# One unit's orders loaded in two parts, and the last pair's stores shared by two queues

## The chip, the cores and the metric

The kernel runs on 8 cores of one Trainium2 chip; each core works on 4 of 32 sequences and exchanges nothing with the others. The time of a run is the device time of the slowest core, in microseconds (us).

## What is computed

A tokenizer, one layer of gated delta attention and a gated feed-forward net. Only the tokenizer and its link to the layer matter here:

```python
coeff = jax.lax.complex(xi[..., 0], xi[..., 1]) * sqrt_eig        # 32 x 256 (l) x 257 (m)
x = jnp.einsum('nlm,mlk->nkm', coeff, pct)                        # sums over l, one 256 x 256 table per order m
u = jnp.fft.irfft(x, n=512, axis=-1, norm='forward')              # 32 x 256 (k) x 512
h = u + attention(layernorm(u))                                   # over the 256 rows k of a sequence
h = h + ffn(layernorm(h))
```

The tables `pct` are 257 x 256 x 256 values in float32, 64 MB, and every core reads all of them.

## The kernel before, in words

**The Legendre sums.** The 256 rows k are cut into two blocks of 128. Each block is summed in 32 steps (words `L` of `ORDER`), 64 in all; a step takes a table of 1 MB (8 orders m) from a ring of three buffers, `T_RING`, and 32 matmuls on TensorE sum it into a PSUM bank (`Legendre.sum`, L238). Two steps make a pair. ScalarE copies its bank into one of two stage buffers (`Legendre.copy`, L246), and four DMAs of 16 KB, one for each group of partitions, store it to a DRAM tensor `z` (`Legendre.store`, L256). A pair fills 8 of the 128 rows of its block in `z`, in order, and a later load puts these rows on 128 partitions. A pair's copy waits until the stores of the pair two before it have landed.

**Who stores.** SyncE issues the tables (`Legendre.load`, L215) and, behind table 2p + 4, the stores of pair p. The last two pairs of a block are stored by ScalarE right behind its copy (`copier_stores`).

**Units.** A unit is two sequences and one block: units 0 and 1 are block 0, units 2 and 3 block 1. The word `z.u` is one DMA on ScalarE's queue (`load_z`, L811): it reads the unit's part of `z`, 512 KB, onto 128 partitions, which are the orders. Units 0, 2 and 3 read into `z_tok`, unit 1 into `w_tok1`. The words `dft0.u` and `dft1.u` transform the orders on TensorE (L564), ScalarE copies half of each result (L844), VectorE joins them, `nx.u` normalizes (L1076) and `xt.u` transposes on TensorE (L574). Then follow the projections (L529) and the attention.

**The order of the work.** `ORDER` is written by hand, one list of words for all five engines; each engine walks the list and does its share of each word, so words of the attention of block 0 stand between the steps of block 1. `a` is a piece of attention weights: GpSimd loads 256 KB into a ring of four (`load_piece`, L1365), ScalarE copies it (L819), VectorE computes the rest (L1029), and then GpSimd loads the piece four places on. `m` is a piece of feed-forward weights (L826 and others). Around the switch of blocks the list reads `L a L a a a z.0 a dft0.0 a dft1.0 nx.0 L m a L xt.0`: step 30, a4, step 31, a5 to a7, the load of unit 0, a8, the transform with a9 in its middle, step 32 and so on.

**The switch.** SyncE does not issue table 32 before unit 0's orders have landed:

```python
        for s in range(L_STEPS):
            if s == H_STEPS:
                sp.wait_ge(z_loaded[0], 16)
            lg.load(sp, s)
```

TensorE has nothing to sum in that time. It runs matmuls whose results nobody reads (`rehearse`, L548): 16 behind step 31, then it waits for the stores of block 0, then 26 more, and then it waits for the orders. At the end of block 1, `z.2` stands behind `ny.0`, `yt.0` and others; it waits until all copies and stores have landed (`legendre_over`) and until the norm of unit 1 has read `z_tok`.

Of the kernel before, what the change touches and what calls it, by code (L numbers as in the profile page):

```python
# [11 lines left out]
P = 128  # L12
# [30 lines left out]
GROUPS = 4  # L43
# [6 lines left out]
LEGENDRE_BANKS = (4, 5)  # L50
T_RING, S_RING = 3, 2
X_CUTS = [0, 32, 96, 176, ORDERS]

# [5 lines left out]
ORDER = """  # L59
L m L L setup m L m L L L m L L m m m L m L L m m L L L m m m L L L L m L m m L L L L m L L m L a L L m m a m L a a L a L a a a  # L60
z.0 a dft0.0 a dft1.0 nx.0 L m a L xt.0 a L k0.0 ba.0 L k1.0 L a z.1 sk.0 bb.0 q0.0 q1.0 a L decay.0 sq.0 L v0.0 L v1.0 L ss.0 L a
sv.0 kk.0 L a vt.0 norm.0 gk.0 qk.0 L gate1.0 t0.0 gq.0 L ct1.0 L tct1.0 lb.0 a dft0.1 ct2.0 L a tct2.0 a dft1.1 ct3.0 L nx.1 L
cr.0 gate0.0 tct3.0 xt.1 ct4.0 L k0.1 tct4.0 ba.1 L k1.1 ct5.0 bb.1 q0.1 tct5.0 L q1.1 sk.1 sq.1 L L v0.1 ct6.0 L decay.1 tct6.0
cr.1 v1.1 w0.0 w1.0 L a oa.0 o.0 L ss.1 og.0 L qk.1 kk.1 ot.0 norm.1 gq.1 L lb.1 gk.1 m L sv.1 h0.0 L L t0.1 h1.0 ln.0 m L vt.1
ct1.1 L ny.0 gate0.1 tct1.1 yt.0 ct2.1 z.2 m gate1.1 tct2.1 m dft0.2 dft1.2 ct3.1 tct3.1 F nx.2 ct4.1 tct4.1 xt.2 F ct5.1 ba.2
k0.2 k1.2 sk.2 tct5.1 bb.2 q0.2 q1.2 ct6.1 decay.2 tct6.1 v0.2 F v1.2 w0.1 w1.1 m o.1 kk.2 sq.2 oa.1 qk.2 sv.2 og.1 ss.2 m d
norm.2 z.3 gq.2 gk.2 gate0.2 F m lb.2 dft0.3 d ot.1 m vt.2 r.2 h0.1 d t0.2 m h1.1 ct1.2 F tct1.2 ln.1 dft1.3 gate1.2 ct2.2 F
# [66 lines left out]
def pair_of(u):  # L134
    return u % PAIRS
# [56 lines left out]
class Legendre:  # L192
# [56 lines left out]

    def store(self, eng, pair):  # L250
        eng.wait_ge(self.copied, pair + 1)
        half, n = divmod(pair, H_PAIRS)
        for g in range(GROUPS):
            rows = self.stage[pair % S_RING][g * GROUP:g * GROUP + R, :].rearrange("r (x k) -> r x k", x=2)
            dst = self.z[half, sl(2 * GROUPS * n + 2 * g, 2)].rearrange("x r k -> r x k")
            eng.dma_start(dst, rows).then_inc(self.stored[pair % S_RING], 16)  # L256


    def copier_stores(self, pair):
        return pair % H_PAIRS >= H_PAIRS - 2  # L260

# [77 lines left out]
def sequence(nc, sb, sem, banks, sems, t, lg, k_of, h_of, w_of, xin, eig, x, sqrt_eig, w_all, const_srcs, z, out):  # L339
# [61 lines left out]
    def xt_pair(buf, u):  # L401
        return buf[:, :, pair_of(u) * T:(pair_of(u) + 1) * T]

    def h_tile(u, j):
        return h_of[u][:, j, :]
# [87 lines left out]
    def sync_program(sp):  # L493
        sp.dma_start(eig[:, :, :], sqrt_eig).then_inc(x_loaded, 16)
        sp.dma_start(xin[:, :, :, :], x).then_inc(x_loaded, 16)
        lg.load_last(sp)

        pair = 0
        for s in range(L_STEPS):
            if s == H_STEPS:  # L500
                sp.wait_ge(z_loaded[0], 16)
            lg.load(sp, s)
            if s == T_RING - 1:
                for dst, src in const_srcs:
                    sp.dma_start(dst[:], src).then_inc(const_loaded, 16)
            if s >= T_RING and (s - T_RING) % 2:
                if not lg.copier_stores(pair):
                    lg.store(sp, pair)
                pair += 1
        for pair in range(pair, L_PAIRS):  # L510
            if not lg.copier_stores(pair):
                lg.store(sp, pair)
        for stage, r in SCHEDULE:
            if stage == "out":
                for j in range(TT):
                    job_emptied(sp, f"down{j}", r)
                    sp.dma_start(out[TT * pair_of(r) + j, sl(block_of(r) * P, P), :], h_tile(r, j)).then_inc(stored, 16)
        sp.wait_ge(stored, 16 * TT * UNITS)

    def tensor_program(pe):  # L520
# [29 lines left out]
        def dft(i, u):  # L550
# [3 lines left out]
            if u == 0 and i == 0:  # L554
                bank_free(pe, job, u)
                rehearse(bank(job, u), 16)
                lg.wait_stored(pe, H_PAIRS)
                rehearse(bank(job, u), 26)
            pe.wait_ge(z_loaded[pair_of(u)], 16 * (block_of(u) + 1))
            bank_free(pe, job, u)  # L560
# [230 lines left out]
    def scalar_program(act):  # L791
# [6 lines left out]
        def legendre(s):  # L798
            if s % 2:
                lg.copy(act, s // 2)  # L800
                if lg.copier_stores(s // 2):
                    lg.store(act, s // 2)

        def load_z(u):
            if block_of(u):
                job_filled(act, "norm", u - 1)
                legendre_over(act)
            else:
                lg.wait_stored(act, H_PAIRS)
            at = sl(pair_of(u) * R // PAIRS, R // PAIRS)  # L810
            act.dma_start(z_in(u), z[block_of(u), :, at, :].rearrange("x r k -> x (r k)")).then_inc(z_loaded[pair_of(u)], 16)  # L811

# [153 lines left out]
        def hid_high(f, r):  # L966
# [3 lines left out]

        one = dict(setup=setup, L=legendre, z=load_z, a=attention_piece, m=piece, dft0=lambda u: dft(0, u), dft1=lambda u: dft(1, u),
                   xt=xt, sk=lambda u: swish("k", u), sq=lambda u: swish("q", u), sv=lambda u: swish("v", u), ss=squares, ba=ba_job,
# [483 lines left out]
```

## Time and profile before

| | us |
|---|---|
| median of 3 runs | 581.27 (581.17 to 581.9) |
| the profiled execution's own time | 577.53 |
| span of its slowest core (core 1), first to last instruction | 575.6 |
| spans of the eight cores | 567.1 to 575.6 |
| TensorE busy in the span | 477.9 (83%) |
| VectorE, ScalarE, GpSimd busy | 332.3, 295.5, 232.5 |
| table loads as a share of the chain that ended last | 20% |

The rows further down come from the same execution, of core 1 where no other is named. Times in them count from the start of the core's span. A releaser behind an arrow is what ended an idle time. In a chain of waits each piece released the next, back from the last instruction. Line numbers (L215) are those of the printed code.

### The profile page before, as it was taken

To read this page: it belongs to the slowest core of one execution; us is meant where nothing else is said; L and a number is where in the kernel's file an instruction comes from. 1 tells how busy PE (TensorE), PEld (TensorE's weight loads), DVE (VectorE), ACT (ScalarE), POOL (GpSimd) and SP (SyncE) were. 2 spreads that over 40 slices of the span, in tenths; PEclk is the share of its full clock that TensorE was granted. 3 is DMA by queue.
4 is the path that set the end of the run, shared out by engine and by line. 5 is a ranking of instruction groups with operands and counts; after the bars stand their busy time and mean duration, and the time that the engine had idled before them with its cause. 6 is when DMAs were issued, how large, how long until landed. Compare 5 with 4: busy or idle time off the path is not lost.

```text
span 575.6 us, 12574 instructions; the slowest of 8 cores (567.1 to 575.6 us)
## 1 busy us (share of the span) xinstructions
PE 477.9 (83%) x4830; PEld 358.2 (62%) x4830; DVE 332.3 (58%) x855; ACT 295.5 (51%) x821; POOL 232.5 (40%) x310
## 2 busy tenths in 40 slices
PE   0336566564879699999899999999999999999996
PEld 0225444443468587877578876688776777566672
DVE  0423532225357525565476988889835676578674
ACT  1025443235237533476356766576735666556773
POOL 2122541224220342007442177662354555366664
PEclk9965555556979899999898999999999999999999
DMA  8999999998699989689420011100000100000101
GB/s 226 335 333 342 329 336 334 331 335 277 205 326 328 323 308 318 236 302 310 171 76 1 2 38 56 38 2 0 2 2 1 38 1 1 37 2 1 37 2 38
DMA packets 19900, 91.80 MB, mean 159 GB/s; under 512 B 3776, under 2 KB 6208, under 8 KB 11520
## 3 DMA queue, kind: packets, MB, share of 16 engines
q1 hardware_dynamic: 14640, 74.73, 39.0%
q0 software_dynamic: 4240, 13.90, 7.1%
q10 hardware_dynamic: 960, 2.36, 1.4%
q8 instruction: 39, 0.64, 0.4%
q14 instruction: 21, 0.17, 0.1%
HBM read 86.78 MB, written 4.19 MB: 158 GB/s over the span
## 4 chain that ended last, share of the span: by engine, by line
PE 51%; DMA 21%; DVE 11%; ACT 5%; issue 4%; POOL 4%; SPq 2%; ACTq 0%; DVEq 0%; POOLq 0%
DMA table<-in_table 20%; PE bank L529 12%; PE bank L735 10%; PE bank L238 8%; PE bank L749 6%; PE bank L642 2%; PE bank L574 2%; DVE ch_k L1160 2%; PE bank L564 2%; PE bank L687 1%; DVE acc_u L1256 1%; SPq L256 1%; PE bank L675 1%; POOL acc_u L1354 1%; DVE ch_v L1160 1%
## 5 line engine op out<-in xcount | busy, mean ns | idle before, releaser
L238 PE MATMUL bank<-table,x_scaled 128*32 128x128 f32 x2048 | 95.6, 343 | 57.8 <-DMA table<-in_table 41.6
L238 PEld LDWEIGHTS bank<-table,x_scaled 128*32 128x32 f32 x2048 | 73.4, 136 | 73.8 <-issue 72.0
L1365 POOL DMA_DIRECT2D w_raw<-in_w_all x49 | 27.4, 559 | 149.4 <-DVE w_below L1043 99.6
L1354 POOL TENSOR_TENSOR acc_g<-acc_g 128x256 f32<-128x256 f32 x44 | 37.1, 843 | 64.1 <-DVE acc_g L1256 63.9
L735 PE MATMUL bank<-yt_hi,w_ternary 128*128 128x256 f16 x264 | 60.1, 274 | 0.9 <-DVE ch_v L1160 0.8
L735 PE MATMUL bank<-yt_lo,w_ternary 128*128 128x256 f16 x264 | 60.0, 274 | 0.0
L246 ACT ACTIVATE z_stage<-bank 128x512 f32<-128x512 f32 x32 | 19.1, 596 | 74.8 <-PE bank L238 74.7
L1256 DVE SCALAR_TENSOR_TENSOR acc_g<-bank,w_scale,acc_g 128x256 f32<-128x256 f32 x88 | 38.4, 478 | 32.6 <-ACT acc_g L957 32.6
L529 PE MATMUL bank<-xt_hi,wa_hi 128*128 128x256 f16 x192 | 52.4, 273 | 0.0
L529 PE MATMUL bank<-xt_hi,wa_lo 128*128 128x256 f16 x192 | 52.3, 273 | 0.0
L529 PE MATMUL bank<-xt_lo,wa_hi 128*128 128x256 f16 x192 | 52.3, 273 | 0.0
L1036 DVE TENSOR_SCALAR w_scale<-w_sum 128x4 f32<-128x4 f32 x33 | 9.7, 295 | 70.8 <-ACT w_above L826 70.5
L957 ACT ACTIVATE acc_g<-bank,w_scale 128x256 f32<-128x256 f32 x88 | 36.9, 471 | 23.6 <-PE bank L735 23.1
L1382 POOL TENSOR_TENSOR w_above<-w_above,w_below 128x512 f16<-128x512 f16 x33 | 38.5, 1168 | 17.4 <-DVE w_below L1043 16.7
L826 ACT ACTIVATE w_above<-w_raw 128x128 f16<-128x128 f32 x132 | 38.8, 299 | 11.6 <-DMA w_raw<-in_w_all 11.6
L1256 DVE SCALAR_TENSOR_TENSOR acc_u<-bank,w_scale,acc_u 128x256 f32<-128x256 f32 x88 | 38.3, 476 | 4.8 <-ACT acc_u L957 4.6
L957 ACT ACTIVATE acc_u<-bank,w_scale 128x256 f32<-128x256 f32 x88 | 36.9, 475 | 8.1 <-POOL hid_lo L1359 7.5
L1354 POOL TENSOR_TENSOR acc_u<-acc_u 128x256 f32<-128x256 f32 x44 | 32.8, 746 | 18.0 <-DVE acc_u L1256 17.9
L1359 POOL TENSOR_TENSOR hid_lo<-acc_u,hid_hi 128x256 f16<-128x256 f32 x44 | 30.2, 687 | 0.8 <-ACT hid_hi L968 0.8
L735 PEld LDWEIGHTS bank<-yt_hi,w_ternary 128*128 128x128 f16 x264 | 26.6, 101 | 6.2 <-DVE ch_v L1160 1.1
L1043 DVE SCALAR_TENSOR_TENSOR w_below<-w_raw,w_half 128x512 f16<-128x512 f32 x33 | 29.2, 884 | 0.0
L735 PEld LDWEIGHTS bank<-yt_lo,w_ternary 128*128 128x128 f16 x264 | 26.0, 98 | 5.1 <-issue 0.7
(212 smaller groups left out, 1166.1 us busy)
## 6 DMA issues: line engine op xcount, KB each, us to landing
table<-in_table SPq DMA_DIRECT2D x64, 1024.0 KB, 9.3
w_raw<-in_w_all POOLq DMA_DIRECT2D x53, 256.0 KB, 7.3
x_in<-in_x SPq DMA_DIRECT2D x1, 2056.0 KB, 12.2
out<-h SPq DMA_DIRECT2D x8, 256.0 KB, 2.1
z<-z_stage SPq DMA_DIRECT2D x112, 16.0 KB
z_tok<-z ACTq DMA_DIRECT2D x3, 512.0 KB, 4.7
dft_sb<-in_dft SPq DMA_DIRECT2D x1, 512.0 KB, 22.3
w_tok<-z ACTq DMA_DIRECT2D x1, 512.0 KB, 9.3
```

The lines of the kernel that those rows point to most:

```text
L238: mm = self.nc.tensor.matmul(out, flat[:, j, m * R:m * R + GROUP], table[:, i, j, :], start=(j == 0 and m > 0), stop=(j == J - 1), tile_po ...
L529: mm = nc.tensor.matmul(out_ap, lhs[a](c), rhs[b](c), start=n == 0, stop=n == 3 * chunks - 1)
L735: mm = nc.tensor.matmul(bank(job, r)[:, sl(at * T, T)], wt[:, n, sl(c * P, P)], y[:, c, :], start=not last, stop=last)
L749: mm = nc.tensor.matmul(bank(job, r)[:, :], a[:, (r * FC + f) % FFN_RING, sl(j * P, P)], b, start=(f == 0 and n == 0), stop=(f == FC - 1 a ...
L826: ins = nc.scalar.activation(above[at][:, sl(c * P, P)], raw_of("m", i)[:, sl(c * P, P)], ACT.Abs, accum_out=w_sum[:, at, c:c + 1])
L957: ins = nc.scalar.activation(acc[kind][:, f_at(f, r) % 2, c, :], bank(job, r)[:, sl(c * T, T)], ACT.Copy, scale=group_scale(f, kind, c))
L1043: nc.vector.scalar_tensor_tensor(by_group(below[i % BELOW_RING][:, :]), w, -1.0, half, ALU.mult, ALU.is_gt).then_inc(compared, 1)
L1256: ins = nc.vector.scalar_tensor_tensor(part, bank(job, r)[:, sl(c * T, T)], group_scale(f, kind, 2 + c), part, ALU.mult, ALU.add)
L1354: nc.gpsimd.tensor_tensor(first, first, second, ALU.add).then_inc(sems[f"{kind}_sum"], 1)
L1359: nc.gpsimd.tensor_tensor(t["hid_lo"][:, at, :], acc["u"][:, f_at(f, r) % 2, 0, :], t["hid_hi"][:, at, :], ALU.subtract).then_inc(sems["hi ...
L1365: pool.dma_start(raw_of(kind, i), w_all[A_PIECES + i if kind == "m" else i]).then_inc(raw_loaded[n % RAW_RING], 16)
L1382: nc.gpsimd.tensor_tensor(tern, tern, below[i % BELOW_RING][:, :], ALU.subtract).then_inc(tern_set, 1)
```

## The change

Unit 0's and unit 2's orders are loaded by two DMAs each. A new word `ze.u` (`early_z`) loads partitions 0 to 95, 384 KB, once 12 of the block's 16 pairs are stored; `z.u` loads the other 32 partitions, 128 KB, once all 16 are. `ze.0` stands behind step 26 and a0, `ze.2` behind step 58 and m22. `z.0` moves from behind a7 to right behind step 31, ahead of a5 to a8. The stores of a block's last pair are shared: groups 0 and 1 by ScalarE, groups 2 and 3 by SyncE, which issues those of block 0 ahead of its wait for the orders. The rehearsals become 10 and 14 matmuls. `z.2` no longer waits for all copies by name and, as `ze.2` does it, no longer for the norm of unit 1. Units 1 and 3 are loaded whole, as before.

```diff
+EARLY_ORDERS = 3 * P // 4
...
 ORDER = """
...
-L m L L setup m L m L L L m L L m m m L m L L m m L L L m m m L L L L m L m m L L L L m L L m L a L L m m a m L a a L a L a a a
-z.0 a dft0.0 a dft1.0 nx.0 L m a L xt.0 a L k0.0 ba.0 L k1.0 L a z.1 sk.0 bb.0 q0.0 q1.0 a L decay.0 sq.0 L v0.0 L v1.0 L ss.0 L a
+L m L L setup m L m L L L m L L m m m L m L L m m L L L m m m L L L L m L m m L L L L m L L m L a ze.0 L L m m a m L a a L a L z.0
+a a a a dft0.0 a dft1.0 nx.0 L m a L xt.0 a L k0.0 ba.0 L k1.0 L a z.1 sk.0 bb.0 q0.0 q1.0 a L decay.0 sq.0 L v0.0 L v1.0 L ss.0 L
...
-cr.1 v1.1 w0.0 w1.0 L a oa.0 o.0 L ss.1 og.0 L qk.1 kk.1 ot.0 norm.1 gq.1 L lb.1 gk.1 m L sv.1 h0.0 L L t0.1 h1.0 ln.0 m L vt.1
+cr.1 v1.1 w0.0 w1.0 L a oa.0 o.0 L ss.1 og.0 L qk.1 kk.1 ot.0 norm.1 gq.1 L lb.1 gk.1 m ze.2 L sv.1 h0.0 L L t0.1 h1.0 ln.0 m L
...
-    def store(self, eng, pair):
+    def store(self, eng, pair, groups=range(GROUPS)):
+        if not groups:
+            return
         eng.wait_ge(self.copied, pair + 1)
         half, n = divmod(pair, H_PAIRS)
-        for g in range(GROUPS):
+        for g in groups:
...
     def copier_stores(self, pair):
-        return pair % H_PAIRS >= H_PAIRS - 2
+        return range(GROUPS if pair % H_PAIRS == H_PAIRS - 2 else GROUPS // 2 if pair % H_PAIRS == H_PAIRS - 1 else 0)
+
+    def loader_stores(self, pair):
+        return range(len(self.copier_stores(pair)), GROUPS)
...
+    def loads_of(u):
+        return 16 if pair_of(u) else 32
...
             if s == H_STEPS:
-                sp.wait_ge(z_loaded[0], 16)
+                lg.store(sp, H_PAIRS - 1, lg.loader_stores(H_PAIRS - 1))
+                sp.wait_ge(z_loaded[0], loads_of(0))
             lg.load(sp, s)
...
             if s >= T_RING and (s - T_RING) % 2:
-                if not lg.copier_stores(pair):
-                    lg.store(sp, pair)
+                if pair != H_PAIRS - 1:
+                    lg.store(sp, pair, lg.loader_stores(pair))
                 pair += 1
         for pair in range(pair, L_PAIRS):
-            if not lg.copier_stores(pair):
-                lg.store(sp, pair)
+            lg.store(sp, pair, lg.loader_stores(pair))
...
-                rehearse(bank(job, u), 16)
+                rehearse(bank(job, u), 10)
                 lg.wait_stored(pe, H_PAIRS)
-                rehearse(bank(job, u), 26)
-            pe.wait_ge(z_loaded[pair_of(u)], 16 * (block_of(u) + 1))
+                rehearse(bank(job, u), 14)
+            pe.wait_ge(z_loaded[pair_of(u)], loads_of(u) * (block_of(u) + 1))
...
-                if lg.copier_stores(s // 2):
-                    lg.store(act, s // 2)
-
-        def load_z(u):
+                lg.store(act, s // 2, lg.copier_stores(s // 2))
+
+        def orders_back(u, of):
+            at = sl(pair_of(u) * R // PAIRS, R // PAIRS)
+            act.dma_start(z_in(u)[of, :], z[block_of(u), of, at, :].rearrange("x r k -> x (r k)")).then_inc(z_loaded[pair_of(u)], 16)
...
+        def early_z(u):
             if block_of(u):
                 job_filled(act, "norm", u - 1)
-                legendre_over(act)
-            else:
-                lg.wait_stored(act, H_PAIRS)
-            at = sl(pair_of(u) * R // PAIRS, R // PAIRS)
-            act.dma_start(z_in(u), z[block_of(u), :, at, :].rearrange("x r k -> x (r k)")).then_inc(z_loaded[pair_of(u)], 16)
+            lg.wait_stored(act, H_PAIRS * block_of(u) + EARLY_ORDERS // (2 * GROUPS))
+            orders_back(u, slice(0, EARLY_ORDERS))
+
+        def load_z(u):
+            if u == UNITS - 1:
+                job_filled(act, "norm", u - 1)
+            lg.wait_stored(act, H_PAIRS * (block_of(u) + 1))
+            orders_back(u, slice(0 if pair_of(u) else EARLY_ORDERS, P))
```

## Rows read from the trace of the kernel before

**Rows 1.** The profile's list of cores: span and mean granted TensorE clock

```profile
core 1: 575.6 us, clock 0.893
...
core 4: 575.4 us, clock 0.905
```

**Rows 2.** Chain of waits, core 1: start us, length us, what ran

```profile
144.57 2.83 DMA z<-z_stage
...
147.48 6.04 DMA z_tok<-z
...
153.93 10.62 DMA table<-in_table
...
164.69 1.94 PE bank L238 x32
...
187.38 10.34 DMA table<-in_table
```

**Rows 3.** Engine times by stretch, core 1; last columns PEclk, DMA share, GB/s

```profile
141.00:147.00 6.00, 5.77 (x48) 2.79 (x40) 2.66 (x5) 3.52 (x6) 1.39 (x4) 0.77 0.47 158
147.00:150.00 3.00, 2.46 (x12) 1.19 (x13) 1.31 (x3) 0.63 (x1) 1.78 (x4) 1.00 0.32 79
150.00:153.00 3.00, 3.00 (x16) 1.28 (x14) 0.00 (x0) 0.00 (x0) 0.07 (x1) 1.00 0.90 220
153.00:156.00 3.00, 2.75 (x13) 2.19 (x12) 0.00 (x0) 0.41 (x2) 0.00 (x0) 1.00 0.64 231
190.00:200.00 10.00, 6.74 (x123) 5.46 (x115) 4.98 (x14) 3.96 (x8) 4.73 (x6) 0.92 1.02 325
268.00:276.00 8.00, 5.96 (x116) 3.61 (x111) 5.24 (x14) 3.83 (x7) 6.91 (x9) 1.00 0.93 318
```

**Rows 4.** Chain of waits, core 1, late in block 1

```profile
268.78 6.89 DMA table<-in_table
```

**Rows 5.** Waits of TensorE, core 1, 262 to 300 us: total, times, longest

```profile
PE bank L238 <- DMA table<-in_table: 2.0, 1, 2.0
```

**Rows 6.** Waits of TensorE, core 4, 262 to 300 us

```profile
PE bank L564 <- DMA z_tok<-z: 0.8, 1, 0.8
```

**Rows 7.** Timeline of ScalarE, core 1: start, length, work, [idle before <-releaser]

```profile
126.47 0.60 ACT L246 ACTIVATE z_stage<-bank 128x512 f32<-128x512 f32 x1 [4.77 <-PE bank L238]
...
143.32 1.70 ACTq L256 DMA_DIRECT2D z<-z_stage  x4
145.07 1.67 ACT L819 ACTIVATE wa_hi<-w_raw 128x512 f16<-128x512 f32 x3 [1.78 <-issue]
...
157.31 0.38 ACT L844 ACTIVATE xn<-bank 128x256 f32<-128x256 f32 x1 [0.82 <-PE bank L564]
```

**Rows 8.** Timeline of SyncE's issues, core 1: stores of pair 11

```profile
112.74 1.73 SPq L256 DMA_DIRECT2D z<-z_stage  x4
```

**Rows 9.** Chain of waits, core 4: start us, length us

```profile
147.09 7.79 DMA z_tok<-z
...
168.04 10.41 DMA z<-z_stage
```

**Rows 10.** DMA issues with size and median time to landing, core 1

```profile
out<-h SPq DMA_DIRECT2D x8, 256.0 KB, 2.1
```

**Rows 11.** Tile z_tok, core 1: time to landing of its three loads

```profile
DMA to landing us min/median/max: 3.9/4.7/6.0
```

**Rows 12.** Groups of instructions, GpSimd, core 1, 146 to 150.5 us

```profile
L1365 POOL DMA_DIRECT2D w_raw<-in_w_all x4 | 2.1, 536 | 3.7 <-DVE wa_lo L1029 3.5 <-issue 0.3
```

**Rows 13.** Timeline of TensorE, core 1: the two rehearsals

```profile
142.57 4.20 PE L548 MATMUL bank<-masks 128*128 128x512 f16 x16
147.54 5.77 PE L548 MATMUL bank<-masks 128*128 128x512 f16 x26 [0.77 <-DMA z<-z_stage]
```

**Rows 14.** Tile w_raw, core 1: time to landing of its loads

```profile
DMA to landing us min/median/max: 2.9/7.3/12.9
```

**Rows 15.** Timeline of VectorE, core 1: unit 0's normalization

```profile
161.45 1.00 DVE L1076 TENSOR_SCALAR xn<-h,small_pairs 128x512 f32<-128x512 f32 x2 [0.83 <-POOL small_pairs L1304]
```

More of the change, by code:

```diff
@@ L51 @@
 T_RING, S_RING = 3, 2
+EARLY_ORDERS = 3 * P // 4
 X_CUTS = [0, 32, 96, 176, ORDERS]
 ORDER = """
-L m L L setup m L m L L L m L L m m m L m L L m m L L L m m m L L L L m L m m L L L L m L L m L a L L m m a m L a a L a L a a a
-z.0 a dft0.0 a dft1.0 nx.0 L m a L xt.0 a L k0.0 ba.0 L k1.0 L a z.1 sk.0 bb.0 q0.0 q1.0 a L decay.0 sq.0 L v0.0 L v1.0 L ss.0 L a
-sv.0 kk.0 L a vt.0 norm.0 gk.0 qk.0 L gate1.0 t0.0 gq.0 L ct1.0 L tct1.0 lb.0 a dft0.1 ct2.0 L a tct2.0 a dft1.1 ct3.0 L nx.1 L
+L m L L setup m L m L L L m L L m m m L m L L m m L L L m m m L L L L m L m m L L L L m L L m L a ze.0 L L m m a m L a a L a L z.0
+a a a a dft0.0 a dft1.0 nx.0 L m a L xt.0 a L k0.0 ba.0 L k1.0 L a z.1 sk.0 bb.0 q0.0 q1.0 a L decay.0 sq.0 L v0.0 L v1.0 L ss.0 L
+a sv.0 kk.0 L a vt.0 norm.0 gk.0 qk.0 L gate1.0 t0.0 gq.0 L ct1.0 L tct1.0 lb.0 a dft0.1 ct2.0 L a tct2.0 a dft1.1 ct3.0 L nx.1 L
 cr.0 gate0.0 tct3.0 xt.1 ct4.0 L k0.1 tct4.0 ba.1 L k1.1 ct5.0 bb.1 q0.1 tct5.0 L q1.1 sk.1 sq.1 L L v0.1 ct6.0 L decay.1 tct6.0
-cr.1 v1.1 w0.0 w1.0 L a oa.0 o.0 L ss.1 og.0 L qk.1 kk.1 ot.0 norm.1 gq.1 L lb.1 gk.1 m L sv.1 h0.0 L L t0.1 h1.0 ln.0 m L vt.1
-ct1.1 L ny.0 gate0.1 tct1.1 yt.0 ct2.1 z.2 m gate1.1 tct2.1 m dft0.2 dft1.2 ct3.1 tct3.1 F nx.2 ct4.1 tct4.1 xt.2 F ct5.1 ba.2
-k0.2 k1.2 sk.2 tct5.1 bb.2 q0.2 q1.2 ct6.1 decay.2 tct6.1 v0.2 F v1.2 w0.1 w1.1 m o.1 kk.2 sq.2 oa.1 qk.2 sv.2 og.1 ss.2 m d
+cr.1 v1.1 w0.0 w1.0 L a oa.0 o.0 L ss.1 og.0 L qk.1 kk.1 ot.0 norm.1 gq.1 L lb.1 gk.1 m ze.2 L sv.1 h0.0 L L t0.1 h1.0 ln.0 m L
+vt.1 ct1.1 L ny.0 gate0.1 tct1.1 yt.0 ct2.1 z.2 m gate1.1 tct2.1 m dft0.2 dft1.2 ct3.1 tct3.1 F nx.2 ct4.1 tct4.1 xt.2 F ct5.1
+ba.2 k0.2 k1.2 sk.2 tct5.1 bb.2 q0.2 q1.2 ct6.1 decay.2 tct6.1 v0.2 F v1.2 w0.1 w1.1 m o.1 kk.2 sq.2 oa.1 qk.2 sv.2 og.1 ss.2 m d
 norm.2 z.3 gq.2 gk.2 gate0.2 F m lb.2 dft0.3 d ot.1 m vt.2 r.2 h0.1 d t0.2 m h1.1 ct1.2 F tct1.2 ln.1 dft1.3 gate1.2 ct2.2 F
@@ L969, in hid_high @@
                                  ACT.Copy).then_inc(sems["hid_hi"], 1)
-        one = dict(setup=setup, L=legendre, z=load_z, a=attention_piece, m=piece, dft0=lambda u: dft(0, u), dft1=lambda u: dft(1, u),
+        one = dict(setup=setup, L=legendre, ze=early_z, z=load_z, a=attention_piece, m=piece, dft0=lambda u: dft(0, u), dft1=lambda u: dft(1, u),
                    xt=xt, sk=lambda u: swish("k", u), sq=lambda u: swish("q", u), sv=lambda u: swish("v", u), ss=squares, ba=ba_job,
```

## The prediction, made before the changed kernel ran

> **What bounds the kernel now.** I read first the list of cores [rows 1]: the slowest decides, and core 1 (575.6 us) and core 4 (575.4 us) are level. Then the chain of waits of core 1 over the switch from block 0 to block 1 [rows 2]. The last of the four stores of step 31's pair is issued at 144.57 us and has landed 2.83 us later; then unit 0's orders are loaded, 6.04 us; then the second table of block 1 is issued at 153.93 and awaited until step 33 starts at 164.69. So table loading stands still while 64 KB are stored and 512 KB read back. The times by stretch show how still [rows 3]: the DMA moves 158 GB/s from 141 to 147, 79 to 150, 220 to 153, against 325 at 190 to 200, where it is saturated (share 1.02). There the chain again stands on a table, issued at 187.38 and awaited 10.34 us [rows 2]: block 1 begins bound by bytes. Later TensorE bounds, but near the end of the sums there is one more table on the chain, issued at 268.78 and awaited 6.89 us [rows 4]; TensorE is idle 2.0 us for it [rows 5]. After the sums the load of unit 2's orders is just hidden on core 1, and costs TensorE 0.8 us on core 4 [rows 6].
>
> **The early load of unit 0 (ze.0).** It stands behind a0 on ScalarE, which is idle for 4.77 us before its copy at 126.47 [rows 7], so its one issue is hidden. It waits for pair 11's stores, issued from 112.74 to 114.47 [rows 8]. The longest landing of a store behind table loads that I saw is 10.41 us [rows 9], so 124.9 at the latest, still ahead of 126.47. If it came later, step 27's copy, queued behind it, would be late, and pair 13's stores and table 31 with that. The 384 KB go through engines saturated with tables: 393 KB / 325 GB/s = **+1.2 us** on step 31's table (bounds 0 and 1.2).
>
> **The last pair's stores.** Four issues take ScalarE 1.70 us [rows 7]. With two of them on SyncE, which has nothing else to do then (table 32 waits for z), the last comes two issues earlier: **-0.85 us** (0 to -0.85).
>
> **The late load.** 128 KB instead of 512 KB. Nearest rows: a 256 KB store lands in 2.1 us [rows 10]; the fastest 512 KB load of orders took 3.9 [rows 11], less 384 KB at 325 GB/s leaves 2.7; the load of the switch itself less the same is 4.8. I take 2.7, as the direction and the tensors are the same: 6.04 - 2.7 = **-3.3 us** (-1.2 to -3.9). The Trainium skill, page "DMA: Bandwidth & Descriptors", section "Anatomy of one DMA", gives, for a DMA of GpSimd's, about 2.0 us fixed plus bytes / 436 GB/s. By it the load would take 2.3 us, and the sum would be 0.4 us lower; no row here shows a 128 KB load.
>
> Direct sum: 1.2 - 0.85 - 3.3 = -2.95, so table 33 is issued at about 151.0 instead of 153.93.
>
> **What z.0's move ahead of a5 to a8 gives back.** The three copies at 145.07 [rows 7] ran while the stores landed; VectorE's part followed, and then GpSimd's loads of the next weights, four of 256 KB between 146 and 150.5 [rows 12]. Now they stand behind the wait for the stores and z.0's issue, some 3 us later against the end of step 31, and their loads fall into the time of the tables. How much did they move in the gap? Up to 153.5: 79 x 3 + 220 x 3 + 231 x 0.5 = 1.01 MB, less 0.52 MB of orders, leaves 0.49 MB [rows 3], 1.5 us of a full DMA. Against that, the engines are idle for 36% of 153 to 156, 1.1 us, at the tables' start, which the late weight loads can fill. So **+0.9 us** (0.4 to 1.5). Step 33 and the step behind the table of 187.38 (step 41) come 2.05 us earlier, and TensorE's work behind them too.
>
> **Rehearsals.** 16 matmuls took 4.20 us and 26 took 5.77 [rows 13]. Ten take about 2.6 to 2.9, end before the stores have landed and leave an idle time near the present 0.77; fourteen take 14 x 0.222 = 3.1, 0.4 more than the load. That delays unit 0's transform by 0.4, not the tables. They were waiting time and gain nothing. If the granted clock fell from 1.00 to the lower level, the transform's 16 matmuls (0.21 each, 2.75 us for 13 in rows 3) would double, +3.4 us. The normalized rows would be there at 162.9 by that, and step 33 ends at 164.6 ahead of their transposes: still hidden.
>
> **Unit 2 (ze.2 and z.2).** ScalarE issues 384 KB behind step 58 and m22, and SyncE issues table 61 once step 58 is summed (268.78), so the two go together, about 1 us apart. That stretch already moves 318 GB/s at a share of 0.93 [rows 3], and TensorE has no cushion at that step: it waits 2.0 us as it is. So **+1.2 us** (0 if the queue serves table 61 first, at most 1.2). For core 1 the smaller z.2 gives nothing, for core 4 0.8 us back [rows 6]. SyncE's two stores of pair 31 have cover: no table follows. ze.2 waits for pair 27's stores, which stand on SyncE behind table 58, three tables back. If they land late, the copy of step 59, silu of v and then pair 29's stores and table 63 are late with it. Tables 61 and 62 are out by then, so I cost that at nothing. Two more issues on ScalarE, some 0.4 us each by its stores (1.70 / 4), delay copies that wait for TensorE anyway. Unit 1's and unit 3's loads are unchanged.
>
> **Sum.** Core 1: -2.05 + 1.2 = -0.85 us. Core 4 had 7.79 us for its load of orders [rows 9], 1.75 more to lose, and 0.8 at unit 2: down to -3.4, or -1.7 if all that 1.75 were weight loads that come back. The slowest core decides, and a core is slowest partly because its switch took long. I take -1.4, nearer to core 1. Against the profiled execution's own 577.53 us that is 576.1; the median of the runs is 3.74 us above that execution, and with the same difference the prediction is 581.27 - 1.4 = **579.9 us**.
>
> **Rivals.**
> - Nothing is gained (581.0, chance 0.27). What speaks for it: the bytes are the same, and from 154 to 200 they are the limit [rows 3]. Only idle DMA time can be saved. If the weight loads give back the full 1.5 us and ze.2 costs its 1.2, core 1 has -2.95 + 1.5 + 1.2 = -0.25. Against it: core 4's longer gap. The Trainium skill, same page, section "Rules for kernel authors", says of two transfers to disjoint partition halves "Don't bother", as both use the same engines, and advises one transfer. By that rule this rival is the outcome. The trace agrees that the bytes compete in the saturated stretches, but not that the engines are busy at 147 to 150, where their share is 0.32.
> - The whole gain carries (578.0, chance 0.15). Weight loads fill idle engines only, and ze.2 is served behind table 61: -2.95 on core 1, about -4.7 on core 4; taken together -3.3. For it: the idle 36% at the tables' start. Against it: the share of 0.93 in that stretch.
> - Slower (583.5, chance 0.15). ScalarE has a9 between the two halves of unit 0's transform, and a9's weights are now asked for at about 149.6, after a5. Let them land x us later: a9's copy 0.6, then 162.45 - 157.31 = 5.1 us to the normalized rows [rows 7, 15], so 155.3 + x. Step 33 ends at 166.6 - 2.05 = 164.6; beyond x = 9.3 the weights decide. Weight loads take 7.3 us in the median and up to 12.9 [rows 14]. At 12.9 the rows come at 168.2, 3.6 us later than forecast: -1.4 + 3.6 = +2.2. Against it: these are the first bytes after the late load, with idle engines, so I expect 4 to 6 us.
> - Within the forecast (chance 0.43) the slowest core gains 0.5 to 2.7 us.
>
> **How the numbers follow.** About 0.2%, 1.2 us, is what a measurement of this kernel can tell from no change. Faster by more: 0.29 of the forecast case, all 0.15 of the whole gain, 0.02 of the rest: 0.46. Same: 0.13 and 0.22 from the first two cases, 0.02 from the slower one: 0.37. Slower: 0.13 of the slower case, 0.03 from the no-gain case whose small costs add up and 0.01 from the forecast: 0.17. The range: the forecast with all terms at their low ends is -1.4 - 0.6 - 0.5 - 1.2 = -3.7, 577.6; at the high ends -1.4 + 2.1 + 0.6 = +1.3, 582.6. The full blockage lies outside. I widen it to **577.4 to 582.8**. The forecast case alone is 578.6 to 580.8.
>
> **What would show it.** From the end of step 31's matmuls (the first rehearsal starts at 142.57 [rows 13]) to the issue of table 33 it was 11.4 us; forecast 7.2 on core 1. The late load lands in 2.1 to 3.9 us. From the same start to the landing of the table awaited at 197.7 [rows 2], 55.2 us become about 52. TensorE waits over 3 us for table 61. The four weight loads are issued behind z.0. Wrong would be: step 31's table not later by about 1 us; a switch shorter by 3 us and step 41 not earlier (no-gain rival); ScalarE idle over 4 us in front of a9 (slower rival); table 61 no later (whole gain). A granted clock below 1.00 between the second rehearsal and the transform would speak against the rehearsals costing nothing, if the transposes then waited for VectorE.

## The result and the profile after

The changed kernel is slower: 582.31 us in the median of 20 runs (580.73 and up), against 578.77 for 20 runs of the kernel before on the same chip; ratio 1.0062 [1.0044, 1.0081] (in brackets the 95% interval), some 3.6 us. The forecast was a gain of 1.4. Some executions of either kernel run slower on one half of the chip or on both; the ratios leave them out, and among the profiled executions only f1's is one.

That 582.31 lies inside the range of 577.4 to 582.8 is luck: the range was built on 581.27 from three runs of the kernel before, which twenty runs put at 578.77. As a change the range was -3.9 to +1.5 us, and +3.6 lies outside.

The list of cores of the profiled execution after: span and mean granted TensorE clock.

```profile
core 0: 583.4 us, clock 0.895
core 1: 574.5 us, clock 0.887
...
core 4: 577.9 us, clock 0.888
...
core 7: 581.1 us, clock 0.950
```

Core 1 is 1.1 us shorter than in [rows 1]; but the slowest core is now core 0, 7.8 us above core 1's old span. Single cores scatter by this much, so I read the means over the eight cores of both executions. The two executions themselves took 585.02 and 577.53 us, twice as far apart as the medians, so a line of this table alone proves little; the experiments repeat it. The marks are the starts of ScalarE's copies behind each pair of steps:

```
us, mean of 8 cores          before   after   difference
start to step 27              126.3   126.7      +0.4
step 27 to 31                  15.9    18.0      +2.1    early load of unit 0
step 31 to 41                  55.8    54.4      -1.4    the switch
step 41 to 57                  63.5    65.2      +1.7
step 57 to 63                  21.0    22.5      +1.5    early load of unit 2
step 63 to the end            289.5   290.1      +0.6
span                          572.0   576.8      +4.8
```

For core 1 the forecast had +1.2 in the second line, -3.25 in the third (-0.85 for the stores, -3.3 for the late load, +0.9 given back) and +1.2 in the fifth. So the switch gains less than half of its forecast, and the two early loads cost more. First the chain of waits of core 1 over the switch (start us, length us, what ran), the answer to [rows 2]:

```profile
143.44 0.61 ACT z_stage L247
144.07 0.27 SPq L259
...
144.38 4.12 DMA z<-z_stage
148.57 3.22 DMA z_tok<-z
151.81 0.36 SPq L216
...
152.21 13.00 DMA table<-in_table
...
187.72 8.36 DMA table<-in_table
```

The late load fell from 6.04 to 3.22 us. But the stores, issued in half the time, landed no earlier on this core: 4.1 us from the first issue to the last landing before (143.32 [rows 7] to 147.40, which is 144.57 + 2.83 [rows 2]), 4.4 now (144.07 to 148.50, which is 144.38 + 4.12). And the table issued behind the switch, awaited 10.62 before, takes 13.00. The same chain on core 0, with the late table of block 1 at its end:

```profile
145.99 3.80 DMA z<-z_stage
...
149.87 3.13 DMA z_tok<-z
...
153.42 12.67 DMA table<-in_table
...
189.29 10.23 DMA table<-in_table
...
273.74 8.11 DMA table<-in_table
...
281.99 1.94 PE bank L239 x32
```

The engine times by stretch of core 1, to be laid beside [rows 3] (last columns PEclk, DMA share, GB/s):

```profile
147.00:150.00 3.00, 1.37 (x7) 0.69 (x8) 0.39 (x1) 1.05 (x2) 0.00 (x0) 1.00 0.17 51
150.00:153.00 3.00, 2.98 (x14) 1.66 (x13) 2.10 (x4) 1.14 (x3) 2.12 (x4) 1.00 0.41 117
153.00:156.00 3.00, 2.55 (x12) 1.90 (x10) 1.35 (x3) 1.31 (x4) 0.07 (x1) 1.00 0.88 330
```

The gap is shorter but emptier: from 150 to 153 the share was 0.90, now it is 0.41, as orders and weights no longer fill it. Summed from 135 to 165 over five-microsecond stretches, as a mean of the eight cores, the DMA engines are idle for 6.6 us before and 7.2 after. So no idle DMA time was saved. The bytes are the same, and from 154 us on they are the limit, so idle DMA time was the only thing to be gained.

Where the weights went is seen in GpSimd's timeline, core 0 (start, length, work, [idle before <-releaser]): the loads stand behind z.0, beside three tables.

```profile
151.90 0.54 POOL L1383 DMA_DIRECT2D w_raw<-in_w_all  x1 [5.66 <-DVE wa_lo L1047]
152.70 1.60 POOL L1383 DMA_DIRECT2D w_raw<-in_w_all  x3 [0.27 <-issue]
```

ScalarE's timeline, core 0: the issue of the early load delays nothing, as ScalarE is idle for 5.10 us before its next copy, and behind the late one a9's copy (156.35) waits 0.89 us for its weights.

```profile
121.50 0.35 ACTq L815 DMA_DIRECT2D z_tok<-z  x1
121.82 0.62 ACT L837 ACTIVATE wa_hi<-w_raw 128x512 f16<-128x512 f32 x1
127.54 0.60 ACT L247 ACTIVATE z_stage<-bank 128x512 f32<-128x512 f32 x1 [5.10 <-PE bank L239]
...
156.35 0.63 ACT L837 ACTIVATE wa_hi<-w_raw 128x512 f16<-128x512 f32 x1 [0.89 <-DMA w_raw<-in_w_all]
```

DMA issues of core 0 with size and median time to landing: the early loads and the late ones.

```profile
z_tok<-z ACTq DMA_DIRECT2D x2, 384.0 KB, 9.8
...
z_tok<-z ACTq DMA_DIRECT2D x2, 128.0 KB, 3.1
```

What the early load does to the stream, engine times by stretch of core 0:

```profile
126.00:128.00 2.00, 1.48 (x28) 1.03 (x20) 0.00 (x0) 0.46 (x1) 0.00 (x0) 0.50 0.92 233
128.00:130.00 2.00, 0.00 (x0) 0.00 (x0) 0.64 (x3) 1.30 (x9) 0.00 (x0) 0.50 0.93 247
```

The engines count as busy (shares of 0.92 and 0.93), and move 233 to 247 GB/s where [rows 3] showed 325 in a saturated stretch. That was in no step of mine.

Last, TensorE's timeline on core 0. Step 61 before:

```profile
270.07 1.08 PE L238 MATMUL bank<-table,x_scaled 128*32 128x128 f32 x32 [1.73 <-DMA table<-in_table]
```

The rehearsals and step 61 after:

```profile
144.94 3.92 PE L558 MATMUL bank<-masks 128*128 128x512 f16 x10
149.93 3.18 PE L558 MATMUL bank<-masks 128*128 128x512 f16 x14 [1.08 <-DMA z<-z_stage]
153.05 3.72 PE L574 MATMUL bank<-dft_sb,z_tok 128*128 128x256 f32 x16
...
281.99 1.94 PE L239 MATMUL bank<-table,x_scaled 128*32 128x128 f32 x32 [3.26 <-DMA table<-in_table]
...
284.33 0.63 PE L539 MATMUL bank<-wa_hi,xt_hi 128*128 128x512 f16 x1
284.76 0.63 PE L539 MATMUL bank<-wa_lo,xt_hi 128*128 128x512 f16 x1
...
288.37 0.38 PE L539 MATMUL bank<-wa_lo,xt_hi 128*128 128x512 f16 x1
288.59 0.38 PE L539 MATMUL bank<-wa_hi,xt_lo 128*128 128x512 f16 x1
```

On this core the wait for table 61 grew from 1.73 to 3.26 us. Behind it the step takes 1.94 us instead of 1.08, and the projections start 0.43 us apart (284.33, 284.76) before they fall back to 0.22 (288.37, 288.59). The granted clock is 0.50 from 282 to 288 us, the lower of its two levels (1.2 GHz). In the mean of the eight cores the wait grew from 1.9 to 2.5 us, on core 1 from 2.04 to 2.51.

### The profile page after: what moved, and what is told of

Its sections match the earlier page's. It is cut to its first block, busy times and chain, and to the rows that moved or that the text cites. A ratio compares the mean times of both kernels' runs of the same rounds, so it can differ in the third digit from the quotient of the medians.

```text
span 583.4 us, 12540 instructions; the slowest of 8 cores (571.7 to 583.4 us)
## 1 busy us (share of the span) xinstructions
PE 476.1 (82%) x4812; PEld 357.1 (61%) x4812; DVE 335.0 (57%) x855; ACT 295.3 (51%) x821; POOL 232.9 (40%) x310
## 3 DMA queue, kind: packets, MB, share of 16 engines
HBM read 86.78 MB, written 4.19 MB: 156 GB/s over the span
## 4 chain that ended last, share of the span: by engine, by line
PE 53%; DMA 23%; DVE 10%; issue 5%; ACT 4%; POOL 3%; SPq 1%; DVEq 0%; ACTq 0%; POOLq 0%
DMA table<-in_table 22%; PE bank L539 13%; PE bank L745 10%; PE bank L239 9%; PE bank L759 6%; PE bank L652 2%; PE bank L584 2%; PE bank L574 2%; PE bank L697 1%; DVE acc_u L1274 1%; PE bank L685 1%; POOL acc_u L1372 1%; DVE ch_v L1178 1%; PE bank L695 1%; POOL hid_lo L1377 1%
## 5 line engine op out<-in xcount | busy, mean ns | idle before, releaser
L1372 POOL TENSOR_TENSOR acc_u<-acc_u 128x256 f32<-128x256 f32 x44 | 32.9, 748 | 18.2 <-DVE acc_u L1274 18.1
## 6 DMA issues: line engine op xcount, KB each, us to landing
dft_sb<-in_dft SPq DMA_DIRECT2D x1, 512.0 KB, 22.5
```

The costliest lines, as they stand in the source:

```text
L1372: nc.gpsimd.tensor_tensor(first, first, second, ALU.add).then_inc(sems[f"{kind}_sum"], 1)
```

## The experiments

Each line of times is a mean over the eight cores of one profiled execution; a ratio is to the kernel before, timed on the same chip.

**Which part costs?** Four versions of the changed kernel. In the first, ze.0 is two DMAs; in the second, unit 2 is loaded whole by z.2; in the third, unit 0 whole by z.0, still ahead of a5; in the fourth, z.0 stands behind a7 again.

```diff
# e1_early_64_32
-            orders_back(u, slice(0, EARLY_ORDERS))
+            orders_back(u, slice(0, P // 2))
+            orders_back(u, slice(P // 2, EARLY_ORDERS))
# e2_no_ze2
-... gk.1 m ze.2 L sv.1 ...
+... gk.1 m L sv.1 ...
# e3_no_ze0
-... L m L a ze.0 L L m m ...
+... L m L a L L m m ...
# e4_z0_behind_a7
-... L a L z.0 a a a a dft0.0 ...
+... L a L a a a z.0 a dft0.0 ...
```

> The changed kernel with each early load cut into two DMAs, of 64 and of 32 partitions. In the changed kernel the mean bandwidth of the eight cores falls from 329 to 262 GB/s at 125 to 130 us, just behind the early load of unit 0, at an unchanged DMA share, and the copies of step 29 come 2.3 us later than before, where the bytes alone explain 1.2. Theory A, the shape: 96 partitions on 16 DMA engines move badly next to the tables. Then this kernel keeps 300 GB/s or more in that stretch, step 29 is 1.2 us later than before instead of 2.3, unit 2's load gains too, and the time is 1.5 to 2.5 us over the kernel before instead of 3.6. Theory B, the place: any reading of these orders between tables costs that. Then the dip stays at 250 to 270 GB/s and the time at +3.6 us.

> The changed kernel without ze.2: unit 2 is loaded whole behind the sums, as before. Theory A and B alike: the early load of unit 2 delays table 61 by its bytes and a little more, and gives back less than 0.5 us; so this kernel is 1.0 to 1.8 us faster than the changed one, +1.8 to +2.6 us against the kernel before. Rival C, unit 2's early load is harmless and the later steps only inherit: no difference, +3.6 us.

> The changed kernel without ze.0: unit 0 is loaded whole at z.0, still ahead of a5 to a8. Theory A and B: step 31's copy is at the time of before (142.2 us in the mean of the cores instead of 144.7), the switch is about 3 us longer again, and the time is +1 to +2.5 us against the kernel before, from unit 2 (1.3) and the later weight loads. Rival D, the order of the weight loads is what costs: then this kernel is not faster than the changed one, +3.5 us or more.

> The changed kernel with z.0 back behind a7, so that three weight copies and their next loads run while the stores land. Rival D: the wait of table 33 from issue falls from 12.7 back to about 10.6 us and the time by 1.5 to 2 us, to about +1.8 us against the kernel before. Theories A and B: the weights' bytes must move anyway before the saturated stretch ends, so the gain is under 1 us, +2.8 us or more.

Ratios: e1 1.0077 [1.0051, 1.0103], e2 1.0047 [1.0027, 1.0068], e3 1.0046 [1.0021, 1.0071], e4 1.0097 [1.0069, 1.0125]. Without ze.0 steps 27 to 31 take 16.3 us; with it 18.1 (e2), 18.3 (e1) and 18.7 (e4). Without ze.2 steps 57 to 63 take 20.6 us; with it 22.5 (e1), 23.4 (e3) and 23.8 (e4). With one of the two left out the kernel is still slower, about 2.7 us each, a little more than expected; two times 2.7 is more than the loss with both, but each of the two intervals is 2.4 to 2.9 us wide. Cutting ze.0 in two (e1) helps neither its stretch nor the time.

e4 is no faster than the changed kernel, so z.0's place ahead of the weights is not what costs. It shows something else. On the mean core, from the copy of step 31 to the issue of the first table takes 11.0 us before, 8.0 in the changed kernel and 9.6 in e4; yet steps 31 to 41 take 53.6 us in e4, less than the 54.4 of the changed kernel, and step 33 comes 19.8 us behind step 31 instead of 22.2. How long this chain is does not decide when the next steps come.

Core 0 of e3, the stretches shown above for the changed kernel:

```profile
126.00:128.00 2.00, 1.35 (x28) 1.38 (x32) 0.73 (x3) 1.20 (x9) 0.00 (x0) 0.50 1.02 332
128.00:130.00 2.00, 1.55 (x20) 0.90 (x12) 0.80 (x2) 0.84 (x4) 0.68 (x2) 0.50 0.92 311
```

The dip to 240 GB/s is gone with the load. Behind ze.2 the rate falls too: at 4 to 8 us behind its issue it is 280 and 291 GB/s in the changed kernel, 264 and 255 in e3.

**Is it the early loads together?** g1 is the changed kernel without both, with all else kept (z.0 ahead, shared stores, 10 and 14 rehearsals); g2 the changed kernel itself; g3 the kernel before with z.0 right behind step 31; g4 is g1 with 16 and 26 rehearsals.

```diff
# g1_no_early, against the changed kernel
-... a ze.0 L ... gk.1 m ze.2 L ...
+... a L ... gk.1 m L ...
-            orders_back(u, slice(0 if pair_of(u) else EARLY_ORDERS, P))
+            orders_back(u, slice(0, P))
# g4_no_early_rehearse, against g1
-rehearse(bank(job, u), 10)
+rehearse(bank(job, u), 16)
-rehearse(bank(job, u), 14)
+rehearse(bank(job, u), 26)
# g3_before_z0_ahead, against the kernel before
-... L a L a a a z.0 a dft0.0 ...
+... L a L z.0 a a a a dft0.0 ...
```

> The changed kernel without either early load; z.0 ahead of a5 to a8, the shared stores and the short rehearsals stay. If the two early loads are the whole loss, it comes out level with the kernel before or under it: in the profiles so far the kernel without ze.0 was 0.7 us ahead of before at step 57 (mean of the cores), and the one without ze.2 lost nothing from there on, so -1.0 to +0.3 us. If the order of z.0 or the short rehearsals cost too, +1 us or more.

> The changed kernel once more, unaltered, on the same chip as its parts: +3 to +5 us against the kernel before. The size here is what the parts of this call are taken from.

> The kernel before with z.0 right behind step 31, ahead of a5 to a8, and nothing else. If the later weight loads hurt (the term of 0.4 to 1.5 us in the forecast), it is +0.4 to +1.5 us. If they use idle DMA time and let the orders land undisturbed, -0.5 to -1.8 us: in the kernel without ze.0 step 41 came 1.8 us earlier than before.

> No early loads, z.0 ahead, stores shared, and rehearsals of 16 and 26 again. If the short rehearsals cost by the lower granted clock at 160 to 170 us (0.60 in the changed kernel, 0.87 to 0.97 before), it is 0.5 to 1.5 us faster than the same without them; if tables are what TensorE waits for there, no difference beyond 0.3 us.

Ratios: g1 0.9988 [0.9971, 1.0006], g2 1.0078 [1.0057, 1.0099], g3 0.9995 [0.9981, 1.0010], g4 0.9989 [0.9969, 1.0008]. This is the clearest result: the whole loss goes with the early loads (g1 against g2, on one chip), and the rest of the change is worth nothing that can be measured. g1, g3 and g4 lie within 0.12% of the kernel before, with intervals that reach 0.3% down and 0.1% up. g3 was expected to gain at least 0.5 us or to lose at least 0.4, and did neither: its chain from the copy of step 31 to the first table is 9.6 us instead of 11.0, and steps 31 to 41 take 56.0 us, against 55.8 in the profile of the kernel before.

**Why does the load cost more than its bytes?** f1 to f3 are g1 (unit 0 loaded whole at z.0) with one additional load at ze.0's place, whose data is overwritten by z.0, which waits for it: the same rows of `z` again (f1), a piece of a table instead (f2), 128 partitions of 3 KB of it (f3). f4 is the changed kernel with 64 partitions in both early loads.

```diff
# f1, f2, f3
+act.dma_start(z_in(0)[0:EARLY_ORDERS, :], z[0, 0:EARLY_ORDERS, 0:R // PAIRS, :] ...)
+act.dma_start(z_in(0)[0:EARLY_ORDERS, :], lg.source[0, 0, 0:EARLY_ORDERS, 0:4 * T])
+act.dma_start(z_in(0)[:, 0:3 * T], lg.source[0, 0, :, 0:3 * T])
# f4_early_64
-EARLY_ORDERS = 3 * P // 4
+EARLY_ORDERS = P // 2
```

> No early loads but one extra DMA in ze.0's place: the same 384 KB of z to the same 96 partitions, then unit 0 loaded whole at z.0 (the output is the reference's). Measure: the copies of steps 27 to 31 in the mean of the cores, 16.4 us without an early load in this stretch (15.9 to 16.8 in five profiles) and 18.2 with it (18.0 to 18.7 in five), and the mean bandwidth at 125 to 130 us, 329 to 340 GB/s without and 262 to 286 with. All theories: 18.2 us and the dip.

> The same extra DMA with its source in the table tensor: 96 partitions, 4 KB each, rows 8 KB apart, as in z. Theory A, the shape (96 partitions): 18.2 us and the dip. Theory B, reading z, which the stores have just written and go on writing: 17.6 us (the bytes, 1.2 us) and 310 GB/s or more.

> The same 384 KB from the table tensor, to 128 partitions of 3 KB each. Theory A: 17.6 us and no dip (310 GB/s or more). Theory B: the same. Only if any transfer between tables costs more than its bytes: 18.2 us.

> The changed kernel with 64 instead of 96 partitions in both early loads (256 KB early, 256 KB late). If the early bytes are what costs, copies of steps 27 to 31 come 17.6 us apart (+1.2 instead of +1.8), the wait before step 61 falls by about 0.4 us, and the late load takes 0.3 us more: 1.0 to 1.5 us faster than the changed kernel, +2.5 to +3.5 us against before. If it is the presence of a load and not its size, as slow as the changed kernel, +4 us.

Steps 27 to 31 take 18.0 us (f1; 17.7 on cores 4 to 7), 18.4 (f2), 19.0 (f3) and 17.6 (f4; ratio 1.0058 [1.0026, 1.0090], too wide to tell from the changed kernel). For f1 to f3, and for h3 to i2 below, there are too few runs for a ratio. The rate in stretches of 2 us, counted from the issue of the load on each core:

```
GB/s, mean of 8 cores     0-2  2-4  4-6  6-8  8-10
g1, no load there         312  336  355  310  301
changed kernel, ze.0      301  343  256  240  318
e1 (64 + 32)              316  337  285  262  309
f1 (z)                    330  334  261  260  318
f2 (table)                315  342  286  238  334
f3 (128 x 3 KB)           332  332  270  242  333
f4 (64)                   316  336  287  282  355
```

In g1 the stretches are counted from where ze.0 stood. Neither the number of partitions nor the source makes the dip: each load has it 4 to 8 us behind its issue.

**Does the fallen clock behind table 61 matter, and is it destination or place?** h1 is the changed kernel with 16 matmuls of 256 columns, whose results nobody reads, ahead of step 61's wait; h2 is g1 with the same. h3 is f1 with the additional load into `w_tok1`; h4 is f2 with it behind step 16.

```diff
# h1_fill_61, h2_no_early_fill_61
+            if s == L_STEPS - 3:
+                idle = lg.banks[s // 2 % 2][:, 2 * P:4 * P]
+                for _ in range(16):
+                    nc.tensor.matmul(idle, t["masks"][:, 0:P], t["masks"][:, P:3 * P], start=True, stop=True)
             lg.sum(pe, s)
# h3_extra_96_to_w_tok1
-act.dma_start(z_in(0)[0:EARLY_ORDERS, :], ...)
+act.dma_start(z_in(1)[0:EARLY_ORDERS, :], ...)
# h4_extra_96_at_step_16
-... L L m m m L L L L m L m m L L L L ...
+... L L m m m L L ze.0 L L m L m m L L L L ...
```

> The changed kernel with 16 idle matmuls of 256 columns ahead of step 61's wait for its table, into columns that the step overwrites. In the changed kernel that wait is 3 to 4 us on most cores, and on 5 to 7 of 8 cores the time from step 61 to step 62 is 5.8 to 7.1 us instead of 4.2, with the granted clock at its lower level behind the wait. If the clock is the second part of what unit 2's early load costs, 61 to 62 becomes 4.2 us on all cores and the kernel is about 1 us faster than the changed one (+3.5 us against before where the changed one has +4.5). If the longer time has another cause (the table's bytes, work that waits for them), it stays at 5.8.

> No early loads (0.9988 of the time of before in its own run), with the same 16 matmuls ahead of step 61. Two of eight cores had the lower clock behind that wait before; so 0 to 0.5 us faster than without, 0.998 to 0.999 of the time of before, if they never make the table's step late.

> As the extra 96 partitions of z, but written to w_tok1, the tile into which unit 1's load goes without a dip. If the place in SBUF makes the dip, the bandwidth 4 to 8 us behind its issue stays at 320 GB/s or more and steps 27 to 31 take 17.6 us. If not, 240 to 290 GB/s there and 18.0 to 18.4 us.

> The extra 384 KB (from the table tensor) issued behind step 16 instead of step 26, in the middle of block 0. If any third stream between tables costs that, the dip to 240 to 290 GB/s appears 4 to 8 us behind its issue there, and steps 17 to 21 come 1.8 us later in all. If the stretch behind step 26 is special (more weight pieces in flight), no dip and 1.2 us.

Ratios: h1 1.0035 [1.0012, 1.0059], h2 0.9995 [0.9974, 1.0015]. TensorE's timeline of core 0, first g2, where nothing fills the wait:

```profile
283.43 1.93 PE L239 MATMUL bank<-table,x_scaled 128*32 128x128 f32 x32 [4.05 <-DMA table<-in_table]
...
290.38 1.08 PE L239 MATMUL bank<-table,x_scaled 128*32 128x128 f32 x32
```

Then the same core in h1:

```profile
279.85 1.92 PE L555 MATMUL bank<-masks 128*128 128x256 f16 x16
282.81 1.08 PE L239 MATMUL bank<-table,x_scaled 128*32 128x128 f32 x32 [1.04 <-DMA table<-in_table]
...
287.00 1.08 PE L239 MATMUL bank<-table,x_scaled 128*32 128x128 f32 x32
```

Step 61 to step 62 took 6.95 us, and takes 4.19. In g2 seven of eight cores have step 61 or what follows at the lower level, in h1 one: core 2, whose wait of 2.11 us remains behind the fill, has the projections 0.43 us apart (281.03, 281.45). All eight were expected to be free of it. Steps 57 to 63 fall from 23.9 us in g2 to 22.1, but the changed kernel and e1 have 22.5 without the fill. The level of the clock is thus a real part of ze.2's price, and the fill takes most of that part back; the bytes stay. h1 was not timed beside the changed kernel. Its ratio lies 0.3 to 0.4% below the two of that kernel (1.0062, 1.0078), but the intervals overlap, so a gain in the whole time is not shown. A loss against the kernel before is still there: h1's interval lies above 1. In h2 there was little to take back.

h3: 18.8 us for steps 27 to 31, with 282 and 251 GB/s at 4 to 8 us. h4: 273, 269 and 274 GB/s at 4 to 10 us behind an issue at 83.0, where h2 has 312, 325 and 356 in the same place, and step 27 comes 2.6 us later than in h2 (130.7 against 128.1), with 1.8 expected. Destination and place are out too.

**The third queue or the form?** z.1, also on ScalarE's queue and into a saturated stream, shows no dip (323 GB/s over the 12 us from its issue in the changed kernel, and no 2 us of it under 313). i1 is f2 with 128 partitions of 4 KB, as z.1; i2 has f2's additional load on SyncE's queue, behind table 28.

```diff
# i1_extra_128_of_4_kb
+act.dma_start(z_in(0), lg.source[0, 0, :, 0:4 * T])
# i2_extra_96_on_sync_queue
             lg.load(sp, s)
+            if s == 28:
+                sp.dma_start(z_in(0)[0:EARLY_ORDERS, :], lg.source[0, 0, 0:EARLY_ORDERS, 0:4 * T])
```

> The kernel without early loads, with one extra load at ze.0's place: 128 partitions of 4 KB, 512 KB, the form and size of z.1, whose stretch shows no dip (328 GB/s in the 12 us from its issue). Its bytes are 1.6 us at 325 GB/s, so step 27 to step 31 becomes 16.7 + 1.6 = 18.3 us by bytes alone, with 320 GB/s or more in every 2 us. If the dip hangs on place and neighbours and not on form, it stays (240 to 290 GB/s at 4 to 8 us behind the issue) and the steps take 19.0 us or more.

> The same with the extra load of 96 partitions of 4 KB issued by SyncE, between table 28 and table 29, and not by ScalarE. If the dip comes from a third queue beside the tables' and the weights', it is gone: 320 GB/s or more in every 2 us, step 27 to step 31 17.9 us (16.7 + 1.2). If it comes from the bytes wherever they are queued, the dip stays and the steps take 18.2 us or more, or steps 28 and 29 take the same time earlier.

i1: 19.1 us, 282 and 265 GB/s at 4 to 8 us. i2: 18.8 us, 325 and 233 there. Engine times by stretch of core 0 of i2:

```profile
126.00:128.00 2.00, 1.36 (x28) 0.91 (x20) 0.00 (x0) 0.58 (x2) 0.00 (x0) 0.50 1.08 259
128.00:130.00 2.00, 1.59 (x32) 1.51 (x32) 0.75 (x3) 1.18 (x9) 0.00 (x0) 0.50 0.94 252
```

So both guesses fall: the dip needs neither a third queue nor a form other than z.1's. The Trainium skill, page "DMA: Bandwidth & Descriptors", section "Rules for kernel authors", says that spreading DMAs over issuing engines gives no bandwidth, as all use the same 16 engines; i2 against f2 (18.8 and 18.4) agrees. What makes the same engines slower for some 4 us, and why z.1's stretch escapes, stays open. In every version all eight cores issue the load at about the same time; no run has it on one core alone, so whether the cores disturb each other is not known.

## Why the prediction was wrong

The step that failed is the one from a shorter chain to an earlier step 41. The prediction took 4.15 us off the chain over the switch (0.85 for the stores, 3.3 for the late load), gave 0.9 back for the weight loads, and counted -3.25 from step 31 to step 41. Measured are -1.4, and -0.7 over more versions. The two early loads were too cheap as well. All errors go the same way. Six profiles have the real ze.0 of 384 KB (the changed kernel, g2, e1, e2, e4, h1) and six have not (the kernel before, e3, g1, g3, g4, h2); for unit 2 five stand against five, without the fills of h1 and h2. Means in us:

```
                             with   without   difference   forecast, core 1
step 27 to 31                18.2    16.5       +1.7          +1.2
step 31 to 41                54.7    55.4       -0.7          -3.25
step 57 to 63                23.2    21.0       +2.2          +1.2
sum                                             +3.2          -0.85
idle DMA time, 135 to 165     7.1     6.2       +0.9
```

The sum agrees with the 3.6 us of the medians. The executions are from several chips, and single ones scatter by about 1 us in the second line. Within one chip it is -0.7 from g1 to g2, 0.0 from h2 to h1, and +1.2, +0.6 and -0.4 from e3 to e1, e2 and e4; none of them comes near -3.25.

- **The switch at -2.05** (direct sum -2.95, give-back 0.9) failed most. The chain did get shorter, though less than forecast: on the mean core, from the copy of step 31 to the first table, 11.0 us became 8.0. But step 33 came 22.2 us behind step 31, before 21.8, and what of the 3.0 was left at step 41 were 1.4. So the give-back was 1.6, not 0.9: on core 1 the table issued behind the gap is awaited 2.4 us longer (13.00 against 10.62). The idle DMA time says why: with the split load there is more of it, not less (last line of the table). e4 and g3 fit: there the chain changes by 1.6 and 1.4 us, and step 41 does not follow. Core 1 came nearest to the forecast: 52.8 us from the first rehearsal (143.32) to the landing of the table (187.72 + 8.36 = 196.08), "about 52" forecast from 55.2.
- **The stores at -0.85** gave 0.1 to 0.4. I counted the issue time on ScalarE, but the start of the load of orders hangs on the last landing. From the copy of step 31 to the issue of z.0 it is 4.9 us in the mean of the cores with four issues on one engine (the kernel before, g3), and 4.5 to 4.8 with two on each of two (the changed kernel, g1, g2, g4).
- **The late load at -3.3** was nearly right: it took 3.2 and 3.1 us on cores 1 and 0 for 2.7, inside 2.1 to 3.9. The estimate of 2.3 us worked out from the Trainium skill, page "DMA: Bandwidth & Descriptors", section "Anatomy of one DMA", for a DMA of GpSimd's, was 0.9 short of core 1's 3.2; z.2, of the same size, landed in 2.2 us on core 1. The way to the issue of table 33 was 8.9 us on core 1 and 8.5 on core 0, where 7.2 was forecast.
- **The early load at 1.2 us** (bounds 0 and 1.2) cost **1.7 us**. I took bytes over the saturated rate and called that the upper bound. The bytes explain 1.2; the rest fits the dip in rate. The additional loads of table data cost more (f2 18.4, i2 18.8), so it is a load's price in this stream, not the price of reading `z`.
- **Unit 2 at +1.2** cost 2.2 us: 1.5 from before to after, 3.0 from g1 to g2 (20.9 and 23.9). On top of the bytes stand the dip in rate, and the lower clock behind a longer wait for table 61, which the prediction had named only for the transform at the switch. Over 3 us were forecast for that wait on core 1; it was 2.51 there, over 3 on two cores, and 3.5 in the mean of g2. Core 4's 0.8 us could not pay for that.
- **Right:** ze.0 hidden on ScalarE (idle 5.10 us before its next copy); the weights behind z.0 did not block a9 (waits of 0 and 0.89 us), so the slower rival did not come about as I told it; the shorter rehearsals cost nothing (g4 against g1), though ten took 3.6 to 3.9 us where 2.6 to 2.9 was forecast. The granted clock fell (0.60 over 160 to 165 us in the mean of the cores, 0.87 before), but g1, with the same short rehearsals, has 0.89 there. The normalized rows were there well ahead of step 33 (160.7 and 165.34 on core 1).
- **Which case?** The outcome was slower, which I gave 0.17, and 0.13 of that to a mechanism that did not happen. What happened is the nothing-gained rival with its costs adding up, which had 0.03. That rival had the right reason, "only idle DMA time can be saved", and its sign came: the chain was 3 us shorter, and step 41, counted from the start, was not earlier but about 1 us later in the mean of the cores (199.0 and 198.0). The rule of the Trainium skill that I cited beside it (page "DMA: Bandwidth & Descriptors", section "Rules for kernel authors"), not to split a transfer by partitions, pointed the right way.

**Open.** The cause of the dip (above), so the part of it in the 1.7 and 2.2 us is argued from the rates and not shown. Further, e4 has the shortest switch of all and yet the highest ratio; its 23.8 us for steps 57 to 63 are not explained. The 1.7 us between steps 41 and 57 in the first table are probably the difference of two executions: the six versions with ze.0 have 64.9 us there and the six without 64.6.

## What to carry to other kernels

Where bytes are the limit behind a gap, a transfer taken out of the gap gains only if idle DMA time shrinks by it. Sum that idle time over the gap and what follows, before and after, and do not count the shorter chain as gain. Do not take bytes over the saturated rate as the upper bound for a load pushed into a full stream: here 384 KB cost 1.7 us and more instead of 1.2. Where such a load lengthens a wait of TensorE, ask also at which clock the work behind it will run.

## What was not expected of the hardware

- A single load of 256 to 512 KB put into the stream of tables and weights lowered the core's rate from about 330 to between 233 and 291 GB/s for some 4 us, starting 4 to 6 us behind its issue, at a DMA share of 0.94 or more in the mean of the cores. It did so with 64, 96 or 128 partitions, from two sources, to two destinations, on two queues, behind steps 16, 26 and 58; z.1, behind step 36, did not.
- Four stores of 16 KB each had landed 4.1 us behind the first issue when one engine issued them in 1.70 us (core 1 before), and 4.4 (core 1) and 4.1 (core 0) when two engines issued them in 0.7 to 0.8 us.
- After an idle wait of 3.26 us TensorE ran step 61 in 1.94 us at the lower level of its clock (granted 0.50). Core 1 of the kernel before, after 2.04 us, had 1.08 for the step and still 0.43 between the projections behind it, and core 0, after 1.73 us, 1.08 and 0.22. With 1.92 us of unread matmuls ahead of the wait and 1.04 us left idle it stayed at 1.08 and 0.22; with the same matmuls and 2.11 us left idle (core 2 of h1) the projections fell to 0.43.
